# Masks written by ScalarE, gates opened once for ten steps, and a new order of operations in a slot

## The chip, the core and the metric

One core of a Trainium2 chip runs the whole kernel. The time is the device time of one execution in microseconds; lower is better. The engines are named as in the profile: PE (TensorE), ACT (ScalarE), DVE (VectorE), POOL (GpSimd) and SP (SyncE, which issues the transfers). Each works through its own queue in order and waits on semaphores of the others.

## The reference, cut to what matters

An LSTM over 1024 tokens (batch 2, width 256) feeds six layers, each of local attention and a gated feed-forward block:

```python
def step(carry, xw_t):                       # LSTM; xW = x @ Wx + b for all tokens
    a = xw_t + prev_h @ Wh
    i, f, o, g = sigmoid, sigmoid, sigmoid, tanh of the four quarters of a
    next_c = f * prev_c + i * g
    next_h = o * jnp.tanh(next_c)
for i in range(6):
    x = attn_layer(shift_tokens(x), ...) + x  # 16 heads of 64, windows of 64 tokens
    x = ffn_layer(shift_tokens(x), ...) + x   # layer norm, W1, a * gelu(gate), W2
# in attn_layer: q, k normalised, scaled and rotated; then per window
sim = einsum(bq, bk2) * 8                     # a query sees its own window and the one before
sim = where((it < jb) | (it > jb + w) | (jb == -1), -max, sim)
attn = softmax(sim, -1)
```

The output is x plus the result, in float32.

## The kernel before, in words

**Two stages.** `lstm_stage` makes the products x @ Wx and runs the first 136 steps of the recurrence. `layer_stage` then takes the 1024 tokens as 8 chunks of 128, with 6 layers and 2 batch rows: 96 tiles, each of them one *slot*. In the slots of chunks 0 to 6 the recurrence goes on beside the layers: 11 steps in a slot, 10 and 8 in the two slots of a chunk's last layer, 896 in all. The 12 slots of the last chunk have none.

**A slot** is written out by hand, once for each engine. It works on tile x (attention from the scores on, then feed-forward) and on the following tile y (its q, k, v). At the end of each engine's `slot` a list of calls gives the order in that engine's queue; before the change the same list serves slots with and without steps. `Count.wait` (L63) makes an engine wait for the n-th signal of a kind.

**A step** (L176 to L240). PE starts the bank `gates` with a bf16 identity matmul of the 48 columns `xwp` (the token's input product in three bf16 parts, L178), adds 16 matmuls with the first part of h (L182, after the signal `h_hi`) and 32 with all three (L190, after `h_parts`). DVE sums the parts (`gate_sum`, L205), ACT takes the tanh of all gates (L197), DVE makes `uv` (L211) and the new cell (L215), ACT its tanh (L201), DVE h in bf16 (`h_hi`, L220), in float32 (L224), and the second and third bf16 part (L228, L231, L235). Then PE can start the next step. In the lists, `h0_part` is L178 and L182, `h_parts` L190.

**The three parts of the inputs** come from DVE: SP loads eleven rows of input products into `xw32` (`load_steps`), `split_steps` (L1305 to L1318) splits them with four operations a slot, called as `next_steps`.

**Scores** (`scores`, L920 to L946; half h = 0, 1, so q = 0 to 3 of four heads each). For each half PE first writes the mask into the two banks `st` with four bf16 matmuls of an identity with a 128-wide mask (L934: `start=True`, one for each half of rows and of partitions), then adds q k^T (L944, 32 matmuls of 64x64). It waits for the turned q and k, and for half 0 also until the banks are free of the feed-forward block before (`act_gel` 6 and `dve_mul` 6 with `back=1`). ACT makes the exponentials straight out of the bank with the accumulated sum (`exp`, L1186), DVE the row maxima before (`row_max`, `row_bias`) and the division after (`row_inv`, `row_scale`).

**The rest of a slot.** On PE: `qkv` (L905), `turn_p`, `values`, `wo_first`, `wo_last`, `turn_stream` (L1004, x into rows in bank `st[1]` columns 0 and 1), `turn_back` (L1012), `w1_gate`, `w1_val` (L1017), `w2_first`, `w2_last` (L1044, L1052), `turn_qk` (L917). On ACT: `square`, `raw_copy`, `take_v`, `take_turned`, `take_p`, `take_o`, `normalised`, `gelu`, most of them 128x512 copies out of PSUM (L1135). On DVE: `rot_mul` (L1361), `rot_sum`, `rot_floor`, `fin_add` (L1375), `fin_scale` (L1387), `add_attention` (L1417), `stats`, `aggr`, `var`, `standardise` (L1438), `mult` (L1450), `add_ffn`. On POOL: `turn` (L793, the swapped halves of q and k, two for each of c = 0 to 3), `norm` (L801, a power), `v_copy`, `rstd` (L848), copies of edges.

Of the kernel before, what the change touches and what calls it, by code (L numbers as in the profile page):

```python
# [6 lines left out]
BF16 = mybir.dt.bfloat16  # L7
# [4 lines left out]
P = 128  # L12
# [29 lines left out]
STEPS = LEAD + (CHUNKS - 1) * TILE  # L42
PAD = 24
assert 2 * (DEPTH - 1) * SLOTS + sum(LAST_SLOTS) == TILE and LEAD % UNROLL == 0 and STEPS + SLOTS <= SEQ + PAD

# [26 lines left out]
class Lstm:  # L72
# [165 lines left out]
def build_program(nc, x_cols, h0_cols, Wx, Wh, b_cols, Wqkv, qk_scales, Wo, W1, W2, layer_vecs, rotary, masks, identity, out):  # L238
    with ExitStack() as ctx:
# [17 lines left out]
        mask3 = sb("mask3", [P, 3, TILE], BF16)  # L257
        cst_in, sc_in = sem("cst_in"), sem("sc_in")
        tables = (rot, scales, mask3, rotary, qk_scales, masks, cst_in, sc_in)
# [11 lines left out]
def lstm_stage(nc, sb0, sem0, lstm, x_cols, h0_cols, Wx, Wh, b_cols, layer_vecs, identity, ident, ident16, vecs, wqkv, Wqkv, wq_in, weights, tables,  # L271
               xw_dram, k_dram, v_dram):

    with ExitStack() as ctx:
# [50 lines left out]
        rot, scales, mask3, rotary, qk_scales, masks, cst_in, sc_in = tables  # L325
# [7 lines left out]
        def _(sp):  # L333
# [15 lines left out]
            sp.dma_start(mask3[:, :, :], masks).then_inc(cst_in, 16)  # L349
# [113 lines left out]
def layer_stage(nc, sb0, sem0, lstm, x_cols, tables, ident, ident16, vecs, wqkv_, Wqkv, wq_in, weights, xw_dram, k_dram, v_dram, out):  # L463


    with ExitStack() as ctx:
# [20 lines left out]
        xwp = sb("xwp", [P, 2, SLOTS, XWC], BF16)  # L487
        xw32 = sb("xw32", [P, 2, SLOTS, XW32])
        xw_rest = sb("xw_rest", [P, SLOTS, XW32])

        rot, scales, mask3, rotary, qk_scales, masks, cst_in, sc_in = tables
        rotl = sb("rotl", [P, BATCH, 4, DHEAD])
        mask_first = sb("mask_first", [P, 1, TILE], BF16)
# [40 lines left out]
        xw_in = [sem("xw_in0"), sem("xw_in1")]  # L534
        xw_chain, xw_parts = sem("xw_chain"), [sem("xw_parts0"), sem("xw_parts1")]
# [8 lines left out]
        act_st = Count(sem("act_st"), 4)  # L544
        pe_pt = Count(sem("pe_pt"), 7)
# [71 lines left out]

        def first_step(c, l, k, last):
            return c * TILE + (l * (2 * SLOTS) + (LEAD + k * (LAST_SLOTS[0] if last else SLOTS)))
# [29 lines left out]
        def _(sp):  # L649
# [35 lines left out]
            def load_steps(n, step0):  # L685
                passed()
                sp.dma_start(xw32[:, n, :, :].rearrange("p t n -> p (t n)"),
                             xw_dram[:, bass.ds(step0 * XW32, SLOTS * XW32)]).then_inc(xw_in[n], 16)
# [4 lines left out]
            def slot(x, y, steps, last, final, next_l, next_first):  # L693
                if steps.n:
                    if x.k:
                        sp.wait_ge(xw_parts[0], x.it + 1)
                    elif x.it:
                        sp.wait_ge(xw_parts[1], x.it)
                    load_steps((x.k + 1) % 2, next_first)
# [26 lines left out]
            load_steps(0, LEAD)  # L726
# [9 lines left out]
            def layer(c, l, it, recur):  # L736
                n = SLOTS if recur else 0
                slot(Tile(it, 0, c, l), Tile(it, 1, c, l), Steps(first_step(c, l, 0, False), n), False, False, l + 1, first_step(c, l, 1, False))
                slot(Tile(it, 1, c, l), Tile(it, 2, c, l + 1), Steps(first_step(c, l, 1, False), n), False, False, l + 1, first_step(c, l, 2, False))

            def last_layer(c, it, recur):
                l, n = DEPTH - 1, 1 if recur else 0
                slot(Tile(it, 0, c, l), Tile(it, 1, c, l), Steps(first_step(c, l, 0, True), n), True, not recur, 0, first_step(c, l, 1, True))
                slot(Tile(it, 1, c, l), Tile(it, 2, c + 1, 0) if recur else None, Steps(first_step(c, l, 1, True), n), True, not recur, 0,
                     first_step(c + 1, 0, 0, False))
# [11 lines left out]
        def _(pool):  # L757
# [21 lines left out]
            def slot(x, y, steps, last, final):  # L779
# [70 lines left out]
                rot_table(x)  # L850
                turn(y, 0, 0)
                edge_a(x)
                edge_b(x)
                turn(y, 0, 1)
                norm(y, 0)
                turn(y, 1, 0)
                turn(y, 1, 1)
                turn(y, 2, 0)
                turn(y, 2, 1)
                norm(y, 1)  # L860
                v_copy(y, 4)
                rstd(x)
                turn(y, 3, 0)
                turn(y, 3, 1)
                norm(y, 2)
                norm(y, 3)
                edge_b_keep(x)
                v_copy(y, 5)
# [4 lines left out]
        def _(pe):  # L873
# [6 lines left out]
            def slot(x, y, steps, last, final):  # L880
                def h0_part():
                    t, i = steps.next("h0_part")
                    if t is not None:
                        if i == 0:
                            pe.wait_ge(xw_parts[x.k], x.it + 1)
                        lstm.pe_first(nc, pe, t, gates, ident16, xwp[:, x.k, i, :])

                def h_parts():
                    t, i = steps.next("h_parts")
                    if t is not None:  # L890
                        lstm.pe_rest(nc, pe, t, gates)
# [29 lines left out]
                def scores(x, h):  # L921
                    act_tt.wait(pe, x, 2 * h + 2)
                    if h == 0:
                        pe.wait_ge(k_in[x.b], x.it * 16 + 16)
                        act_gel.wait(pe, x, 6, back=1)
                        dve_mul.wait(pe, x, 6, back=1)
                    else:
                        act_st.wait(pe, x, 2)
                    pe.sem_inc(pe_passed, 1)
                    for w in range(2):  # L930
                        rows = mask_first[:, :, :] if w == 0 else mask3[:, 1:2, :]
                        for p in range(2):
                            lo = DHEAD * p
                            nc.tensor.matmul(st[p][w * WINDOW:(w + 1) * WINDOW, :].rearrange("p (g n) -> p g n", g=HG),  # L934
                                             ident16[lo:lo + WINDOW, lo:lo + WINDOW], rows[lo:lo + WINDOW, :, :].broadcast_to([WINDOW, HG, TILE]),
                                             start=True, stop=False, skip_group_check=True)
# [62 lines left out]
                def turn_stream(x):  # L999
# [3 lines left out]
                    for k in range(KT):  # L1003
                        last_ins = nc.tensor.transpose(columns(st[1], k), shifted(xb, x.b, k), ident[:, :])  # L1004
# [17 lines left out]
                def w1_gate(x, j):  # L1022
# [5 lines left out]
                    pe_gate.inc(w1_rows(bank, at, FULL + j, j in (0, 4)))  # L1028
# [27 lines left out]
                scores(x, 0)  # L1056
                qkv(y, 0, 1)
                h0_part()
                h_parts()
                qkv(y, 0, 0)  # L1060
                qkv(y, 1, 1)
                qkv(y, 1, 0)
                h0_part()
                h_parts()
                qkv(y, 2, 1)
                qkv(y, 2, 0)
                turn_p(x, 0)
                scores(x, 1)
                h0_part()
                h_parts()  # L1070
                qkv(y, 3, 1)
                qkv(y, 3, 0)
                turn_p(x, 1)
                qkv(y, 4, 1)
                h0_part()
                h_parts()
                qkv(y, 4, 0)
                values(x, 0)
                turn_p(x, 2)
                h0_part()  # L1080
                h_parts()
                turn_p(x, 3)
                wo_first(x, 0)
                values(x, 1)
# [626 lines left out]
```

## Time and profile before

| | |
|---|---|
| median of 3 runs | 4850.72 us (4850.06 to 4851.27) |
| the profiled execution's own time | 4852.31 us |
| its span, first to last instruction | 4850.5 us |
| mean granted TensorE clock | 0.955 |
| instructions | 190813 |

The span is what the rows below divide; the 1.8 us around it are in the execution's own time alone. In a row of the lists of groups stand line, engine, operation, what it writes and reads, shape and count, then busy time and the mean of one in ns, and the idle time before. In rows in order of time stand the start in us, how long the merged run of instructions took, engine, line, operation and count, and in brackets idle time before it with what ended it. Matmuls are pipelined: the next one starts before the last one ends, so starts are compared with starts.

### The profile page before, as it was taken

What the parts mean: (1) busy time and instruction counts of PE and PEld (TensorE: products, weight loads), DVE (VectorE), ACT (ScalarE), POOL (GpSimd) and SP (SyncE); (2) the same over time, 40 slices, a digit from 0 to 9 for tenths busy, and PEclk for the clock granted to TensorE, in tenths of its full rate; (3) what the DMA queues carried; (4) which work ended last, traced back from release to release, by engine and by line L of the source; (5) the groups of instructions that cost most, each with busy time, mean ns of one, the idle gap of its engine ahead of it and who ended that gap; (6) DMA issues with size and microseconds to landing.
All of it is one profiled execution on the core that took longest, in us unless ns stands there. A gap on an engine that the chain in (4) does not pass through costs nothing.

```text
span 4850.5 us, 190813 instructions
## 1 busy us (share of the span) xinstructions
PE 4632.9 (96%) x79648; PEld 3776.0 (78%) x79648; DVE 3301.2 (68%) x13417; ACT 2636.4 (54%) x8224; POOL 1719.6 (35%) x1979
## 2 busy tenths in 40 slices
PE   8998999999999999999999999999999999999887
PEld 8996777778777787777878777777777778776666
DVE  4445677777777777777777777777777777776554
ACT  2223555555555555555555555555555555556665
POOL 0002333433334333343433333343333433334442
PEclk5556999999999999999999999999999999999999
DMA  4001323223322422332232333233323323323341
GB/s 163 29 20 47 89 85 116 90 88 105 105 89 88 126 85 80 107 114 82 86 124 81 93 116 98 81 99 116 89 82 116 101 80 97 113 89 120 102 140 51
DMA packets 313074, 458.59 MB, mean 95 GB/s; under 512 B 213408, under 2 KB 240672, under 8 KB 298912
## 3 DMA queue, kind: packets, MB, share of 16 engines
q1 hardware_dynamic: 312224, 446.52, 29.7%
q8 instruction: 624, 10.22, 0.9%
q14 instruction: 226, 1.85, 0.1%
HBM read 380.26 MB, written 66.19 MB: 92 GB/s over the span
## 4 chain that ended last, share of the span: by engine, by line
PE 60%; DVE 15%; issue 8%; POOL 4%; ACT 4%; POOLq 0%; DVEq 0%; ACTq 0%
PE mm L905 14%; PE gates L190 13%; PE st L1017 7%; PE gates L182 6%; PE pt L1044 4%; PE st L944 3%; PE tt L917 3%; PE pt L958 3%; DVE qk L1375 3%; DVE qk L1361 3%; POOL va L808 2%; PE pt L1052 2%; DVE pr L1411 2%; PE dd L974 2%; PE st L986 2%
## 5 line engine op out<-in xcount | busy, mean ns | idle before, releaser
L793 POOL TENSOR_TENSOR turned<-raw,rotl 128x256 f32<-128x256 f32 x768 | 713.1, 943 | 1550.9 <-ACT raw L1135 1255.6
L905 PE MATMUL mm<-wqkv,xa 128*128 128x512 f32 x2304 | 1151.8, 611 | 8.1 <-ACT raw L1135 3.9
L190 PE MATMUL gates<-hp,whp 128*128 128x6 bf16 x28672 | 847.8, 165 | 21.8 <-DVE hp L235 21.8
L190 PEld LDWEIGHTS gates<-hp,whp 128*128 128x128 bf16 x28672 | 790.1, 96 | 43.0 <-DVE hp L235 29.1
L1186 ACT ACTIVATE pr<-st,nb,qn 128x128 f32<-128x128 f32 x1536 | 688.3, 464 | 12.7 <-DVE nb L1399 11.8
L197 ACT ACTIVATE state<-gsum 128x16 f32<-128x16 f32 x896 | 195.5, 218 | 886.2 <-DVE gsum L205 879.1
L182 PEld LDWEIGHTS gates<-hp,whp 128*128 128x128 bf16 x14336 | 423.7, 96 | 191.1 <-DVE hp L220 102.8
L905 PEld LDWEIGHTS mm<-wqkv,xa 128*128 128x128 f32 x2304 | 379.0, 190 | 233.9 <-issue 222.0
L182 PE MATMUL gates<-hp,whp 128*128 128x2 bf16 x14336 | 484.7, 163 | 72.0 <-DVE hp L220 72.0
L205 DVE TENSOR_REDUCE gsum<-gates 128x16 f32<-128x48 f32 x896 | 183.4, 205 | 499.6 <-PE gates L190 496.7
L801 POOL TENSOR_TENSOR qn<-ss,power 128x8 f32<-128x8 f32 x192 | 321.3, 1673 | 491.4 <-DVE ss L1370 482.2
L201 ACT ACTIVATE tcell<-state 128x4 f32<-128x4 f32 x896 | 184.8, 206 | 478.8 <-DVE state L215 478.8
L801 POOL TENSOR_TENSOR kn<-ss,power 128x8 f32<-128x8 f32 x192 | 321.3, 1674 | 196.8 <-DVE ss L1370 196.8
L1017 PE MATMUL st<-xnT,w 128*128 128x128 f32 x2688 | 344.9, 282 | 11.3 <-ACT xnT L1135 11.3
L1135 ACT ACTIVATE pT<-pt 128x512 f32<-128x512 f32 x384 | 228.9, 596 | 188.6 <-PE pt L958 187.4
L1017 PEld LDWEIGHTS st<-xnT,w 128*128 128x128 f32 x2688 | 315.6, 193 | 14.2 <-issue 7.2
L1186 ACT ACTIVATION_READ_ACCUMULATOR pr<-st,nb,qn 128x1 f32 x1536 | 326.3, 212 | 0.0
L1375 DVE TENSOR_TENSOR qk<-qk,turned 128x512 f32<-128x512 f32 x384 | 324.6, 866 | 1.5 <-POOL turned L793 1.5
L220 DVE SCALAR_TENSOR_TENSOR hp<-state,tcell 128x4 bf16<-128x4 f32 x896 | 153.8, 172 | 242.1 <-ACT tcell L201 240.7
L1361 DVE TENSOR_TENSOR qk<-raw,rotl 128x512 f32<-128x512 f32 x384 | 276.3, 722 | 43.5 <-ACT raw L1135 43.5
L1411 DVE TENSOR_TENSOR pr<-pr,rden 128x512 f32<-128x512 f32 x384 | 300.4, 782 | 7.0
L958 PEld LDWEIGHTS pt<-ident,pr 128*128 128x128 f32 x1536 | 176.3, 141 | 132.4 <-issue 94.4
(127 smaller groups left out, 9593.2 us busy)
## 6 DMA issues: line engine op xcount, KB each, us to landing
wqkv<-in_Wqkv SPq DMA_DIRECT2D x288, 512.0 KB, 4.4
w<-in_W SPq DMA_DIRECT2D x48, 1408.0 KB, 6.1
wo<-in_Wo SPq DMA_DIRECT2D x48, 1024.0 KB, 4.9
w<-in_W SPq DMA_DIRECT2D x48, 768.0 KB, 4.6
kT<-k_windows SPq DMA_DIRECT2D x96, 256.0 KB, 5.6
va<-v_windows SPq DMA_DIRECT2D x96, 256.0 KB, 5.6
k_windows<-kT SPq DMA_DIRECT2D x96, 256.0 KB, 4.1
v_windows<-vb SPq DMA_DIRECT2D x96, 256.0 KB, 4.6
```

Of the source, the lines that this page charges most:

```text
L182: nc.tensor.matmul(g[:, m * PARTS * BATCH:m * PARTS * BATCH + BATCH], self.whp[:, 2, k, m * P:(m + 1) * P], self.hp[:, k, 0, :], start=Fal ...
L190: last = nc.tensor.matmul(g[:, m * PARTS * BATCH:(m + 1) * PARTS * BATCH], self.whp[:, p, k, m * P:(m + 1) * P], self.hp[:, k, :, :].rearr ...
L793: ins = nc.gpsimd.tensor_tensor(dst[:, :, a, :], src[:, :, 1 - a, :], tab[:, :, a, :].broadcast_to([P, 8, HALF]), ALU.mult)
L801: norm_in.inc(nc.gpsimd.tensor_tensor(qn[:, y.b, hs] if c % 2 == 0 else kn[:, hs], ss[:, y.b, c, :], power[:, 0:8], ALU.pow))
L905: ins = nc.tensor.matmul(mm[c % 2][:, :], shifted(xa, y.b, k), wqkv[:, c, k, :], start=(k == 1), stop=(k == 0))
L958: last_ins = nc.tensor.transpose(columns(pt, n), pr[:, q, n * TILE:(n + 1) * TILE], ident[:, :])
L1017: last_ins = nc.tensor.matmul(columns(bank, at), w1[:, k, tile * P:(tile + 1) * P], xnT[:, k, :], start=(starts and k == 0), stop=(k == KT ...
L1135: return nc.scalar.activation(dst, src, ACT.Identity, **kw)
L1186: ins = nc.scalar.activation(pr[:, q, n * TILE:(n + 1) * TILE], columns(st[q % 2], n), ACT.Exp, bias=nb[:, at:at + 1], scale=qn[:, x.b, he ...
L1361: nc.vector.tensor_tensor(heads(qk[:, c, :]), heads(raw[:, c, :]), tab.broadcast_to([P, 8, DHEAD]), ALU.mult)
L1375: ins = nc.vector.tensor_tensor(qk[:, c, :], qk[:, c, :], turned[:, c % 2, :], ALU.add)
L1411: pr_in.inc(nc.vector.tensor_tensor(dst, dst, rden[:, HG * q:HG * q + HG].rearrange("p (h o) -> p h o", o=1).broadcast_to([P, HG, TILE]), ...
```

## The change

1. **Masks.** The masks become float32, two tiles (for chunk 0 and for later ones). ACT copies one into a score bank (`mask_seed`, four in a slot: q = 0 and 1 for the following tile near the end of a slot, q = 2 and 3 in the tile's own slot). The four mask matmuls of each half go; the score matmuls add onto what ACT wrote, since the bank's written marks stay set: two float32 matmuls in PE's prologue set them, `turn_stream` moves to columns 2 and 3 of `st[1]`, and the first gate matmul there no longer starts the bank.
2. **Gates.** One float32 identity matmul writes the inputs of ten steps (160 columns) into the bank `gates`, at every tenth step (`pe_inputs`); each step then uses its own 48 columns of the bank. The split into three parts on DVE goes (`split_steps`, `next_steps`), and SP loads groups of ten steps two groups ahead into four buffers.
3. **Order.** The lists of PE, ACT, DVE and POOL are new, with one for slots with steps and one for slots without.

```diff
-    def pe_first(self, nc, pe, t, g, ident16, xw_t):
+    def pe_inputs(self, nc, pe, t, g, ident, xw):
         pe.wait_ge(self.gates_summed, t)
-        nc.tensor.matmul(g[:, 0:XWC], ident16[:, :], xw_t, start=True, stop=False, skip_group_check=True)
+        return nc.tensor.matmul(g[:, 0:GROUP * XWC].rearrange("p (n q b) -> p n q b", q=PARTS, b=BATCH)[:, :, 0, :], ident[:, :],
+                                xw.rearrange("p s (m b) -> p (s m) b", b=BATCH), start=True, stop=False, skip_group_check=True)
+
+    def pe_first(self, nc, pe, t, g):
         pe.wait_ge(self.h_hi, t + 1)
...
+                        if (t - LEAD) % GROUP == 0:
+                            n = (t - LEAD) // GROUP
+                            pe.wait_ge(xw_in[n % XBUF], n // XBUF * 16 + 16)
+                            lstm.pe_inputs(nc, pe, t, gates, ident, xw32[:, n % XBUF, :, :]).then_inc(xw_taken, 1)
+                        lstm.pe_first(nc, pe, t, at_step(t))
...
                     if h == 0:
                         pe.wait_ge(k_in[x.b], x.it * 16 + 16)
-                        act_gel.wait(pe, x, 6, back=1)
-                        dve_mul.wait(pe, x, 6, back=1)
-                    else:
-                        act_st.wait(pe, x, 2)
+                    act_mask.wait(pe, x, 2 * h + 2)
                     pe.sem_inc(pe_passed, 1)
-                    for w in range(2):
-                        rows = mask_first[:, :, :] if w == 0 else mask3[:, 1:2, :]
-                        for p in range(2):
...
+                def mask_seed(x, q):
+                    if q == 0:
+                        act_gel.wait(act, x, 4, back=1)
+                    elif q == 1:
+                        dve_mul.wait(act, x, 6, back=1)
+                    else:
+                        act_st.wait(act, x, q - 1)
+                    n = 1 if x.c else 0
+                    act_mask.inc(copy(st[q % 2][:, :].rearrange("p (g n) -> p g n", g=HG), mask2[:, n:n + 1, :].broadcast_to([P, HG, TILE])))
```

The new lists for a slot with steps, in words (S1 to S11 are the steps; on PE a step is `h0_part` and `h_parts`; on ACT G and C are the tanh of the gates and of the cell; on DVE the eight calls of a step are left out except where something stands inside them):

- PE: scores 0, S1, qkv 0 and 1, S2, turn_p 0, qkv 2, scores 1, turn_p 1, S3, values 0, qkv 3, S4, half of qkv 4, wo_first 0, turn_p 2, the other half, S5, turn_p 3, wo_first 1, values 1, S6, wo_last 0 and 1, turn_qk 0, S7 with turn_stream between its two parts, half of qkv 5, turn_qk 1, the other half, turn_back, S8, w1_gate 0 to 4, S9, w1_gate 5, w1_val 4, 0 to 3, S10, turn_qk 2, w2_first 0 and 1, w2_last 0, S11, w2_last 1, turn_qk 3.
- ACT: exp 0 (first of four), G1, the other three, square 0, C1, mask_seed 2, raw_copy 0, exp 1, G2, mask_seed 3, C2, take_p 0, square 1, raw_copy 1, square 2, take_p 1, raw_copy 2, G3, two of exp 2, C3, two more, take_o 0, two of exp 3, G4, one, C4, one, square 3, take_p 2, raw_copy 3, take_v 4, G5, take_p 3, C5, take_o 1, G6, C6, take_turned 0, G7, C7, normalised, G8, C8, take_turned 1, gelu 0 and 1, G9, C9, gelu 2, take_v 5, gelu 3 to 5, G10, C10, take_turned 2, mask_seed 0 and 1 of the following tile, G11, C11, take_turned 3.
- DVE, inside or between steps: row_max 0, row_bias 0 before step 1's gate_sum; row_max 1 before its cell; row_inv 0 after its h; row_bias 1, row_scale 0 before step 2's gate_sum; row_inv 1 before its cell and row_scale 1 after it; rot_mul 0 before its second part of h; row_max 2 and 3; in step 3 row_bias 2 and 3 and rot_mul 1 before uv, rot_mul 2 before h; row_inv 2, row_scale 2, rot_sum 0; in step 4 rot_sum 1 and rot_floor 0 before uv, rot_floor 1 after h; row_inv 3 before the third part of h; fin_add 0, row_scale 3; fin_add 1 before step 5's h; rot_mul 3, fin_scale 1; in step 6 add_attention 0 and 1 after h in float32 and before its second part; rot_sum 2, stats, aggr; in step 7 var before uv, standardise before h; rot_sum 3; rot_floor 3 before step 8's cell, fin_add 2 before its h; fin_add 3 before step 9's cell; mult 0 to 3; mult 4 and 5 before step 10's h; fin_scale 3; add_ffn 0 and 1 before step 11's h.
- POOL: rot_table, edge_a, edge_b, turn 0 and 1, norm 0, half of turn 2, norm 1, the other half, rstd, v_copy 4, norm 2, norm 3, turn 3, v_copy 5, edge_b_keep.

## Rows read from the trace of the kernel before

**Rows 1.** The page, busy time, share of the span and instructions of each engine

```profile
PE 4632.9 (96%) x79648; PEld 3776.0 (78%) x79648; DVE 3301.2 (68%) x13417; ACT 2636.4 (54%) x8224; POOL 1719.6 (35%) x1979
```

**Rows 2.** Busy time (PE PEld DVE ACT POOL), clock, DMA: slots with steps, one, one without

```profile
452.94:4402.03 3949.09, 3832.48 (x68769) 3113.27 (x68768) 2849.05 (x11588) 2237.80 (x7006) 1507.29 (x1722) 1.00 0.32 97
...
2009.27:2056.66 47.39, 46.03 (x837) 37.49 (x837) 33.96 (x142) 26.74 (x84) 17.88 (x20) 1.00 0.21 69
4549.23:4586.06 36.83, 32.33 (x297) 23.26 (x296) 21.17 (x50) 23.21 (x62) 17.65 (x21) 1.00 0.51 155
```

**Rows 3.** PE in order of time, the slot from 2009.27

```profile
2009.27 0.40 PE L934 MATMUL st<-mask_first,ident 64*64 64x512 bf16 x2
...
2009.51 1.04 PE L944 MATMUL st<-kT,qT 64*64 64x128 f32 x32
...
2011.44 0.19 PE L178 MATMUL gates<-xwp,ident 128*128 128x48 bf16 x1
2011.47 0.54 PE L182 MATMUL gates<-hp,whp 128*128 128x2 bf16 x16
...
2012.67 2.82 PE L905 MATMUL mm<-wqkv,xa 128*128 128x512 f32 x6
2015.33 0.19 PE L178 MATMUL gates<-xwp,ident 128*128 128x48 bf16 x1
...
2028.28 0.19 PE L178 MATMUL gates<-xwp,ident 128*128 128x48 bf16 x1
2028.78 0.55 PE L182 MATMUL gates<-hp,whp 128*128 128x2 bf16 x16 [0.31 <-DVE hp L220]
2029.32 0.95 PE L190 MATMUL gates<-hp,whp 128*128 128x6 bf16 x32
...
2039.96 1.02 PE L905 MATMUL mm<-wqkv,xa 128*128 128x512 f32 x2
2041.17 0.41 PE L1012 MATMUL pt<-ident,xn 128*128 128x128 f32 x2 [0.19 <-DVE xn L1438]
...
2041.44 0.54 PE L182 MATMUL gates<-hp,whp 128*128 128x2 bf16 x16
2042.24 0.95 PE L190 MATMUL gates<-hp,whp 128*128 128x6 bf16 x32 [0.26 <-DVE hp L235]
...
2049.45 0.19 PE L178 MATMUL gates<-xwp,ident 128*128 128x48 bf16 x1
2050.23 0.55 PE L182 MATMUL gates<-hp,whp 128*128 128x2 bf16 x16 [0.59 <-DVE hp L220]
```

**Rows 4.** Busy time of each engine (columns as in rows 2), from the last turned k on ACT

```profile
2009.84:2018.26 8.42, 8.42 (x138) 5.24 (x131) 5.18 (x23) 7.07 (x25) 2.69 (x5) 1.00 0.28 64
```

**Rows 5.** ACT in order of time, two 128x512 operations one after another

```profile
2019.49 0.59 ACT L1155 ACTIVATE sq<-mm 128x512 f32<-128x512 f32 x1
2019.96 0.60 ACT L1135 ACTIVATE raw<-mm 128x512 f32<-128x512 f32 x1
```

**Rows 6.** DVE in order of time, from the gate sum to h

```profile
2051.76 0.21 DVE L205 TENSOR_REDUCE gsum<-gates 128x16 f32<-128x48 f32 x1
...
2053.02 0.16 DVE L220 SCALAR_TENSOR_TENSOR hp<-state,tcell 128x4 bf16<-128x4 f32 x1
```

**Rows 7.** DVE in order of time, the same operations beside a turn and apart

```profile
2026.14 1.10 DVE L1411 TENSOR_TENSOR pr<-pr,rden 128x512 f32<-128x512 f32 x1
...
2029.38 0.69 DVE L1411 TENSOR_TENSOR pr<-pr,rden 128x512 f32<-128x512 f32 x1
...
2045.00 0.68 DVE L1375 TENSOR_TENSOR qk<-qk,turned 128x512 f32<-128x512 f32 x1
...
2047.88 1.58 DVE L1375 TENSOR_TENSOR qk<-qk,turned 128x512 f32<-128x512 f32 x1
```

**Rows 8.** PE in order of time, the slot without steps from 4549.23

```profile
4565.52 0.65 PE L958 MATMUL pt<-ident,pr 128*128 128x128 f32 x4 [0.95 <-DVE pr L1411]
...
4576.24 3.36 PE L1017 MATMUL st<-xnT,w 128*128 128x128 f32 x28 [0.99 <-ACT xnT L1135]
```

More of the change, by code:

```diff
@@ L42 @@
 STEPS = LEAD + (CHUNKS - 1) * TILE
+GROUP = 10
+GROUPS = -(-(STEPS - LEAD) // GROUP)
+XBUF = 4
 PAD = 24
[L44 removed]
+assert 2 * (DEPTH - 1) * SLOTS + sum(LAST_SLOTS) == TILE and LEAD % UNROLL == 0 and LEAD + GROUPS * GROUP <= SEQ + PAD and GROUP * GM * PARTS * BATCH <= 512
 class Tile:
@@ L848, in rstd @@
                     rstd_in.inc(nc.gpsimd.tensor_tensor(rsd[:, :], mv[:, 1:2], power[:, 0:1], ALU.pow))
[L850 to L868, printed above, removed]
+                if steps.n:
+                    rot_table(x)
+                    edge_a(x)
+                    edge_b(x)
+                    turn(y, 0, 0)
+                    turn(y, 0, 1)
+                    turn(y, 1, 0)
+                    turn(y, 1, 1)
+                    norm(y, 0)
+                    turn(y, 2, 0)
+                    norm(y, 1)
+                    turn(y, 2, 1)
+                    rstd(x)
+                    v_copy(y, 4)
+                    norm(y, 2)
+                    norm(y, 3)
+                    turn(y, 3, 0)
+                    turn(y, 3, 1)
+                    v_copy(y, 5)
+                    edge_b_keep(x)
+                else:
+                    rot_table(x)
+                    turn(y, 0, 0)
+                    turn(y, 0, 1)
+                    turn(y, 1, 0)
+                    edge_a(x)
+                    norm(y, 0)
+                    turn(y, 1, 1)
+                    turn(y, 2, 0)
+                    norm(y, 1)
+                    edge_b(x)
+                    rstd(x)
+                    turn(y, 2, 1)
+                    edge_b_keep(x)
+                    norm(y, 2)
+                    turn(y, 3, 0)
+                    turn(y, 3, 1)
+                    norm(y, 3)
+                    v_copy(y, 4)
+                    v_copy(y, 5)
             passes(pool, slot, prologue)
@@ L1072, in slot @@
[L1072 to L1084, printed above, removed]
-                turn_qk(y, 0)
-                h0_part()
-                h_parts()
-                wo_first(x, 1)
-                wo_last(x, 0)
@@ L1126, in _, with prologue @@
+            def prologue():
+                for p in range(2):
+                    ins = nc.tensor.matmul(st[p][:, :].rearrange("p (g n) -> p g n", g=HG), ident[:, :],
+                                           ident[:, :].rearrange("p (o n) -> p o n", o=1).broadcast_to([P, HG, TILE]), start=True, stop=True)
+                ins.then_inc(bits_set, 1)
+            passes(pe, slot, prologue)
         @block.scalar
@@ L1336, in one, with gate_sum @@
                         f(nc, dve, t, *a)
-                def gate_sum(): one("gate_sum", lstm.dve_sum, gates)
+                def gate_sum():
+                    t, i = steps.next("gate_sum")
+                    if t is not None:
+                        lstm.dve_sum(nc, dve, t, at_step(t))
                 def uv(): one("uv", lstm.dve_uv)
@@ L1640, in band_masks @@
     none = np.full((WINDOW, WINDOW), MASKED)
-    m = np.stack([np.concatenate(p, 1) for p in ((own, none), (before, own), (own, before))], 1)
-    return np.concatenate([m, m], 0)
+    early, late = (own, none), (own, before)
+    return np.stack([np.concatenate([np.concatenate(first, 1), np.concatenate((before, own), 1)], 0) for first in (early, late)], 1)
 def kernel(x, cond_1024, L0_cond_Wx, L0_cond_Wh, L0_cond_b, L0_ffn_Wqkv, L0_ffn_q_scale, L0_ffn_k_scale, L0_ffn_Wo,
            L0_ffn_ln_g, L0_ffn_ln_b, L0_ffn_W1, L0_ffn_b1, L0_ffn_W2, L0_ffn_b2):
-    import ml_dtypes
     import numpy as np
@@ L1701 @@
         "layer_vecs": np.swapaxes(vecs, 0, 1),
-        "rotary": rotary_tables(np), "masks": band_masks(np).astype(ml_dtypes.bfloat16), "identity": np.eye(P, dtype=np.float32),
+        "rotary": rotary_tables(np), "masks": band_masks(np).astype(np.float32), "identity": np.eye(P, dtype=np.float32),
     }
```

774 lines of the change are left out of this document (457 added, 317 removed).

## The prediction, made before the change was run

> **What bounds the kernel now.** I read the busy shares first, then the stretches, then one slot on PE in order of time, then the other engines beside it. PE is busy 96% of the span, ACT 54%, DVE 68% [rows 1], so PE is the first suspect; but a busy sum counts matmuls that run side by side twice, and it hides short waits. The 84 slots with recurrent steps take 3949.09 us, 47 us each; a slot without steps takes 36.83 [rows 2]. Nearly all slots of 11 steps last 47.39 to 47.41, so one stands for all. In the slot from 2009.27 I subtract from each start on PE the start before it and compare with what the same block takes elsewhere. Nearly all blocks follow one another; there are three places where they don't [rows 3]:
> - step 5 of the slot: its identity matmul at 2028.28, the next weights at 2028.78 instead of 0.03 later: 0.47 waited for h; then 0.54 to L190 where 0.40 is usual: 0.14. Together 0.61.
> - layer norm: two qkv matmuls from 2039.96 end in a transpose at 2041.17, 1.21 later where two take 0.89 (six take 2.66): about 0.35; then 2041.44 to 2042.24, 0.80 instead of 0.40: 0.40 waiting for the third part of h. Together 0.75.
> - step 10: 2049.45 to 2050.23: 0.75, and the same 0.14 again. Together 0.89.
> That is 2.25 us of true waiting in 47.39; the other 45.14 is PE's own work, with a switch of about 0.08 us wherever float32 follows the bf16 steps. So PE bounds the slot, and the order of the queues costs 5% of it.
>
> **Masks.** The four mask matmuls of a score half start together and the scores follow 0.24 us later [rows 3]: they lie in four corners of the array. By durations, 768 of 0.40, they look like several times more; by starts they cost 2 halves x 96 slots x 0.24 = 46 us. All of it is on PE's path, so **-46**. In their place ACT writes four 128x512 copies a slot. No row shows ACT writing a score bank; its nearest rows are 128x512 copies one after another, 0.47 apart, 0.59 long [rows 5]. I take 0.5: 2 us more on an engine that is busy 26.74 of 47.39 us, and bound the four between nothing on the path (all covered; no gain, for nothing on ACT goes away) and 2 us. PE's score matmuls now wait for the seeds. Seeds 0 and 1 come after the previous slot's gelus and its turned q, before the 11th step's gate tanh; seed 1 adds a wait for DVE's last product, with that tanh, the cell tanh and the last turned k queued behind it. DVE has that product about 1.4 us after the tenth step's gates and ACT reaches the seed about 2.2 after, so nothing waits. Seeds 2 and 3 follow ACT's own exps; scores(1) come over 4 us after seed 2 could start.
>
> **Identity matmul.** The bf16 one costs PE 0.03 (2011.44 to 2011.47), 896 times: 27 us, less where PE waits anyway. The new one is float32 over 160 columns, 90 times. A float32 product is two passes; 512 columns take 2.66/6 = 0.443 a pass [rows 3], so 160 take 0.14 a pass and an opening 0.28 to 0.36 with a switch. 90 x 0.3 = 27 us: **the two cancel**. Bounds: 0.14 (one pass only) to 0.8 us (a strided write at a third of the rate), or +14 to -45 us over the run. Its wait for the earlier gate sum is the old one, and for its rows the transfer was issued 20 steps ahead; SP's queue issues 90 transfers of ten steps for 85 of eleven, and its waits on DVE's splitting are replaced by one that lies two groups back: nothing. DVE loses the splitting, about 1.3 us a slot, ahead of exactly the reciprocal and scaling on which step 5 waited.
>
> **The new order.** From a step's last gate matmul to h on PE takes at least 1.5 us: the sum starts 0.04 after, h follows 1.26 later (2051.76 to 2053.02 [rows 6]), and the matmuls 0.21 after that. PE must have that much other work between two steps. Counting blocks by their rows, the gaps were 1.9 to 5 us and become: 2.1 before the first step, then 3.5, 3.9, 2.9, 3.2, 2.6, 2.4, 2.7, 2.4, 2.8, 2.9. None is below 1.5; the shortest old one (16 matmuls of values, before step 10) gets longer. Then what DVE and ACT put inside a chain must fit the rest:
> - steps 1 and 2, ACT: from the last turned k of the slot before to the eighth exp ACT is busy 7.07 of 8.42 us [rows 4]; the same work and two seeds are 8.1 in the new stretch of 8.4, up to the cell tanh of step 2. The cell tanh of step 1 comes 2.3 us after its gates, h reaches PE at 2.8, PE wants it at 3.4. In step 2 four exps delay the gate tanh by 0.4 and a row scaling sits before h: h at 2.3, PE at 3.7. Covered by 0.6 and 1.4.
> - step 5: a fin_add sits before h, but p, Wo and values follow; covered by 0.8.
> - step 6: the second part of h is now queued behind both attention additions, which wait for the last Wo product; and the stream transposes stand between PE's two halves of step 7. These are late by 0.1 to 0.2.
> - layer norm: stats, variance and standardising run in step 7 while PE has two whole qkv pieces and a turn; xn is there about 0.7 before the transposes. The 0.75 goes.
> - step 9: the turned halves on POOL end about when its gates do, so fin_add(3) hardly waits for them; covered by 0.3 to 0.8. The 0.89 ahead of step 10 goes.
> POOL's queue: the edge copies now precede the turns (their inputs are a slot old), rstd follows turn(2,1) and precedes the v copy and two powers. Nothing there is late by this count. Of the two steps whose halves float32 work parts, one is left: one switch less, 0.08 a slot.
>
> **DVE against POOL.** Beside a turn on POOL a row scaling took 1.10 us and one fin_add 1.58; elsewhere in the slot the same two take 0.69 and 0.68 [rows 7]. The Trainium skill, SBUF — State Buffer, "Who interferes with whom", says that a DVE operation with two SBUF inputs and a GpSimd one that reads SBUF exclude each other for a whole instruction. The trace agrees, with 0.4 and 0.9 us for the two; by the rule a new order moves these meetings and does not end them. From the rows I give such meetings 0.4 us a slot: the first row scaling now meets the first turn, and p's first transpose is due right behind it on PE.
>
> **The sum.** New waiting: 0.2 + 0.4 = 0.6 in place of 2.25, so 84 x 1.65 = 139 us. Switches 84 x 0.08 = 7. In the 12 slots without steps the chain of the layer norm is covered by a turn moved into it (0.45 of a wait of 0.99), and a qkv piece now stands between p's last two transposes, where 0.95 was waited (0.45 of it) [rows 8]: 12 x 0.9 = 11. 46 + 27 - 27 + 139 + 7 + 11 = 203. The profiled execution took 4852.3 (span 4850.5 and 1.8 around it), 1.6 above the median of the runs: 4852 - 203 = **4650 us**. The first bf16 stage is unchanged.
>
> **Rivals.** *Waits move rather than go* (B): some 130 operations are reordered, and a late one I put at nothing, above all ACT's full first fifth and DVE against POOL, makes a wait as long as the old. For it: DVE and ACT are in order and each slack above is under 1.5 us. Against: the gaps on PE are longer. If all 2.25 comes back: 4852 - 46 - 7 = 4799; half way some 4740. *Nothing waits at all* (C): 84 x 2.25 + 46 + 7 and 12 x 2 for the other slots is 266: 4586. *ACT becomes the bound* (D), the slower one: seeds 2 and 3 stand ahead of four exps, the tanh of step 2 and PE's transposes, in a stretch with 0.3 us of ACT idle. Longer seeds by x each put h of step 2 late by 2x - 1.5. The gain of 2.4 us a slot is gone at x = 2, a seed of 2.5 us; at 2.8 each it is 84 x 0.6 over 4850, 4900. Against it: 0.59 for every copy of that size. Sharing the bank with PE is the only reason for more. *DVE keeps meeting POOL* (E): eight turns a slot; if three of them hold up a chain by 0.5 us each (the range of [rows 7] is 0.4 to 0.9), with nothing to hide it, 1.5 us in place of my 0.4, 84 x 1.1 more: 4742, the middle of B. It is the rule of the Trainium skill's SBUF — State Buffer named above. That the change does not do what it says I exclude: the masks and bf16 matmuls are deleted outright.
>
> **Chances.** Forecast (4600 to 4700) 0.60; B and E together (4700 to 4840) 0.25; C 0.06; D 0.09. Range 4590 to 4775: it leaves out D and the far end of B. About 0.2% is what a measurement of this kernel can tell. Faster 0.88, same 0.03 (end of B), slower 0.09.
>
> **What would show it.** Right: slots of 45.2 us (and 35.4 without steps); no wait over 0.3 ahead of L182 in steps 5 and 9; scores starting straight after the turned k; seeds of 0.5 to 0.6; about 90 openings of 0.3. Wrong: seeds over 1 us, a wait on PE for them, gaps ahead of L182 summing above 1.2 us a slot, or h's second part late in step 7.

## The result, and the profile after

The changed kernel takes 4595.99 us (median of 4 runs, 4595.18 to 4596.94) where the kernel before took 4851.0 in the same session: ratio 0.9474 [0.9458, 0.949]. The gain is 255 us where 203 were worked out. It lies in the range, 6 above its fast end and 54 below the forecast; the forecast's own bracket of 4600 to 4700 misses it by 4.

The chain that ended last in the kernel before, by engine:

```profile
PE 60%; DVE 15%; issue 8%; POOL 4%; ACT 4%; POOLq 0%; DVEq 0%; ACTq 0%
```

The page of the kernel after, busy time of each engine and the same chain:

```profile
PE 4503.6 (98%) x78168; PEld 3745.5 (82%) x78168; DVE 2990.6 (65%) x13077; ACT 2845.8 (62%) x8600; POOL 1568.6 (34%) x1979
...
PE 80%; issue 3%; POOL 3%; ACT 2%; DVE 2%; POOLq 0%; DVEq 0%; ACTq 0%
```

PE's share rises from 96 to 98% although it has 1480 instructions fewer [rows 1]; 80% of the chain is now on PE, where it was 60%.

The windows of the kernel after (span, then busy time of PE, PEld, DVE, ACT and POOL, granted clock, share and GB/s of the transfers): the 84 slots with steps, one of 11 steps, one without steps.

```profile
452.27:4162.50 3710.23, 3702.97 (x67381) 3084.91 (x67380) 2551.61 (x11252) 2427.46 (x7336) 1371.60 (x1724) 1.00 0.34 103
1915.42:1959.83 44.41, 44.41 (x819) 37.14 (x818) 30.61 (x137) 29.00 (x88) 16.15 (x20) 1.00 0.23 73
4303.53:4338.83 35.30, 32.05 (x290) 22.84 (x289) 20.15 (x48) 24.85 (x67) 16.40 (x21) 1.00 0.55 164
```

Against [rows 2] the slots with steps give 3949.09 - 3710.23 = 239 us, 47.39 to 44.41 each in those of 11 steps; the 12 without give 1.5 each. In the usual slot PE is busy for all of its 44.41 us, where it had 1.36 idle before.

PE in order of time, that slot, the places of [rows 3]: its start (scores straight after the turned k), step 5, the opening ahead of step 6, the layer norm with step 8, step 10.

```profile
1914.89 0.60 PE L948 MATMUL tt<-ident,qk 128*128 128x128 f32 x4
1915.42 1.10 PE L965 MATMUL st<-kT,qT 64*64 64x128 f32 x32
1916.46 0.55 PE L189 MATMUL gates<-hp,whp 128*128 128x2 bf16 x16
...
1934.71 0.54 PE L189 MATMUL gates<-hp,whp 128*128 128x2 bf16 x16
1935.12 0.94 PE L197 MATMUL gates<-hp,whp 128*128 128x6 bf16 x32
...
1938.46 0.54 PE L182 MATMUL gates<-xw,ident 128*128 128x160 f32 x2
1938.83 0.54 PE L189 MATMUL gates<-hp,whp 128*128 128x2 bf16 x16
...
1946.04 0.38 PE L1033 MATMUL pt<-ident,xn 128*128 128x128 f32 x2
1946.26 0.54 PE L189 MATMUL gates<-hp,whp 128*128 128x2 bf16 x16
1946.67 0.94 PE L197 MATMUL gates<-hp,whp 128*128 128x6 bf16 x32
...
1951.96 1.95 PE L1038 MATMUL dd<-xnT,w 128*128 128x128 f32 x16
1953.75 0.54 PE L189 MATMUL gates<-hp,whp 128*128 128x2 bf16 x16
1954.15 0.94 PE L197 MATMUL gates<-hp,whp 128*128 128x6 bf16 x32
```

In steps 5, 8 and 10 the weights' first matmul follows the block ahead, and L197 starts 0.40 after L189: no wait. The score block starts 0.53 after four transposes, which is 0.09 more than they take.

PE's longest waits by releaser, first the kernel before (total us, times, longest):

```profile
PE gates L182 <- DVE hp L220: 72.0, 161, 0.6
PE gates L190 <- DVE hp L235: 21.8, 84, 0.3
PE pt L1012 <- DVE xn L1438: 20.5, 96, 2.3
```

and the kernel after:

```profile
PE pt L1065 <- DVE u L1565: 17.3, 19, 1.3
PE pt L1033 <- DVE xn L1553: 7.7, 12, 2.3
```

No line for h in the slots is left in the list (one of 7.7 us belongs to the first 136 steps, which the change leaves alone). What is left comes 12 or 19 times: in the 12 slots without steps, and in the seven last slots of a chunk, with 8 steps. This view shows less than was lost before, because a matmul's modelled end covers part of a wait. Counted from start to start on PE, waits in the 84 slots went from 193 us to some 11. Of these, 7 are a wait of 0.99 ahead of W2 in the seven slots of 8 steps, which the kernel before has too, and 3 are the first slot's.

### The profile page after: what moved, and what is told of

Its sections match the earlier page's. It is cut to its first block, busy times and chain, and to the rows that moved or that the text cites. A ratio compares the mean times of both kernels' runs of the same rounds, so it can differ in the third digit from the quotient of the medians.

```text
span 4594.5 us, 187731 instructions
## 1 busy us (share of the span) xinstructions
PE 4503.6 (98%) x78168; PEld 3745.5 (82%) x78168; DVE 2990.6 (65%) x13077; ACT 2845.8 (62%) x8600; POOL 1568.6 (34%) x1979
## 4 chain that ended last, share of the span: by engine, by line
PE 80%; issue 3%; POOL 3%; ACT 2%; DVE 2%; POOLq 0%; DVEq 0%; ACTq 0%
PE mm L936 20%; PE gates L197 15%; PE gates L189 7%; PE st L1038 6%; PE st L965 4%; PE pt L1065 4%; PE dd L995 4%; PE pt L979 4%; PE dd L1038 3%; PE tt L948 3%; PE st L1015 3%; PE st L1007 3%; PE pt L1073 2%; ACT pr L1260 1%; POOL kn L809 1%
## 5 line engine op out<-in xcount | busy, mean ns | idle before, releaser
L936 PE MATMUL mm<-wqkv,xa 128*128 128x512 f32 x2304 | 1132.7, 608 | 0.2 <-DVE xa L1438 0.2
L197 PE MATMUL gates<-hp,whp 128*128 128x6 bf16 x28672 | 844.0, 165 | 0.0
L801 POOL TENSOR_TENSOR turned<-raw,rotl 128x256 f32<-128x256 f32 x768 | 593.8, 788 | 730.7 <-ACT raw L1209 443.5
L197 PEld LDWEIGHTS gates<-hp,whp 128*128 128x128 bf16 x28672 | 780.4, 96 | 5.0
L189 PEld LDWEIGHTS gates<-hp,whp 128*128 128x128 bf16 x14336 | 478.6, 96 | 156.8 <-issue 123.5
L189 PE MATMUL gates<-hp,whp 128*128 128x2 bf16 x14336 | 487.1, 163 | 0.0
L809 POOL TENSOR_TENSOR kn<-ss,power 128x8 f32<-128x8 f32 x192 | 361.1, 1881 | 85.6 <-DVE ss L1485 85.6
L1490 DVE TENSOR_TENSOR qk<-qk,turned 128x512 f32<-128x512 f32 x384 | 269.9, 703 | 64.9 <-POOL turned L801 64.1
L218 DVE SCALAR_TENSOR_TENSOR uv<-state 128x8 f32<-128x8 f32 x896 | 161.2, 180 | 214.5 <-ACT state L204 214.5
L227 DVE SCALAR_TENSOR_TENSOR hp<-state,tcell 128x4 bf16<-128x4 f32 x896 | 186.3, 208 | 170.4 <-ACT tcell L208 170.4
L1507 DVE TENSOR_REDUCE mx<-st 128x4 f32<-128x512 f32 x384 | 256.7, 687 | 52.7 <-PE st L965 52.5
L1476 DVE TENSOR_TENSOR qk<-raw,rotl 128x512 f32<-128x512 f32 x384 | 265.0, 690 | 5.8 <-ACT raw L1209 5.2
```

The costliest lines, as they stand in the source:

```text
L197: last = nc.tensor.matmul(g[:, m * PARTS * BATCH:(m + 1) * PARTS * BATCH], self.whp[:, p, k, m * P:(m + 1) * P], self.hp[:, k, :, :].rearr ...
L801: ins = nc.gpsimd.tensor_tensor(dst[:, :, a, :], src[:, :, 1 - a, :], tab[:, :, a, :].broadcast_to([P, 8, HALF]), ALU.mult)
L809: norm_in.inc(nc.gpsimd.tensor_tensor(qn[:, y.b, hs] if c % 2 == 0 else kn[:, hs], ss[:, y.b, c, :], power[:, 0:8], ALU.pow))
L936: ins = nc.tensor.matmul(mm[c % 2][:, :], shifted(xa, y.b, k), wqkv[:, c, k, :], start=(k == 1), stop=(k == 0))
L1476: nc.vector.tensor_tensor(heads(qk[:, c, :]), heads(raw[:, c, :]), tab.broadcast_to([P, 8, DHEAD]), ALU.mult)
L1490: ins = nc.vector.tensor_tensor(qk[:, c, :], qk[:, c, :], turned[:, c % 2, :], ALU.add)
```

## The experiments

Each was compared with the kernel before on its own chip (4849.6 to 4851.2, so the chips agree within 2 us). A gain or loss against the kernel after is the difference to 4596.0. The intervals reach some 8 us to either side, so differences of 7 to 12 us rest on what the traces count, not on the times alone.

**The order alone, on the kernel before**, and its counterpart, **the old order with the seeds and openings**:

```diff
  # order alone: masks by PE, bf16 identity each step, lists of after
- rot_table(x); turn(y, 0, 0); edge_a(x); edge_b(x); turn(y, 0, 1); ...
+ rot_table(x); edge_a(x); edge_b(x); turn(y, 0, 0); turn(y, 0, 1); ...
  # old order: all of the change, lists of before; on ACT
  exp(x, 0, 3)
+ mask_seed(x, 2)
  exp(x, 1, 3); cell_tanh()
+ mask_seed(x, 3)
```

> The kernel before with nothing but the new lists (and the float32 transposes in columns 2 and 3). Theory W: 4851 less 84 x 2.3 of waits, about 20 of switches and 11 in the slots without steps: 4620 to 4645. Rival D: the splitting keeps the waits, 4700 or more.

> Masks by ACT and openings for ten steps, but the old lists for all engines. Theory W: the masks' 40 us and, with the splitting gone, the 0.61 ahead of step 5 at most: 4760 to 4812, with the waits in the layer norm and ahead of step 10 still there. Rival D: most of the 2.3 us of waiting goes with DVE's work: under 4700.

Order alone: 4636.6 us, ratio 0.9557 [0.9541, 0.9573]: 215 of the 255 us, as the theory had it. The old order with everything else: 4906.2, ratio 1.0113 [1.0096, 1.013], so 1.1% **slower** than the kernel before, and far outside both expectations. PE's waits in the old order with seeds and openings:

```profile
PE gates L189 <- DVE hp L227: 69.2, 143, 0.7
PE st L944 <- issue: 68.0, 97, 1.4
PE gates L197 <- DVE hp L242: 22.2, 77, 0.3
```

The old waits are all there (the one ahead of step 5 too, which the expectation let go with the splitting), and there is a new one ahead of the scores. Its origin, ACT and then PE in order of time in one slot of that kernel:

```profile
2035.13 0.20 ACT L208 ACTIVATE tcell<-state 128x4 f32<-128x4 f32 x1
2035.28 0.60 ACT L1141 ACTIVATE st<-mask 128x512 f32<-128x512 f32 x1
```

```profile
2034.74 0.60 PE L958 MATMUL pt<-ident,pr 128*128 128x128 f32 x4
2035.98 1.10 PE L944 MATMUL st<-kT,qT 64*64 64x128 f32 x32 [0.64 <-issue]
```

Four transposes take 0.44, and scores that wait for nothing start 0.53 after their start; here it is 1.24, because seed 3 stands on ACT behind eight exps and a cell tanh and ends at 2035.88. That is 0.71 in a slot. In the new order seed 3 stands behind the same eight exps, but ahead of the cell tanh, and PE has a qkv piece of 1.8 us between the transposes and the scores: the seed ends at 1923.76 and the scores start at 1924.67. The slots without steps lose 0.9 each in the old order. So a seed costs nothing only where ACT reaches it before PE does.

**Masks back on PE**, in the new order (PE writes them with four bf16 matmuls a half; no seeds):

```diff
- mask_seed(x, 2)
+ nc.tensor.matmul(st[p][...], ident16[...], mask3[...], start=True, stop=False)
```

> Theory W (waits: PE's own work bounds the slot; the new order took away the 2.3 us a slot in which PE waited; masks cost PE their starts): 96 slots x 2 x 0.24, less the 0.05 by which a score block now starts later, so 35 to 46 us more than the changed kernel, 4631 to 4642; no new waits on PE. Rival M (masks cost PE what their records last): 78 to 156 us more. Rival A (ACT's seeds hold PE up somewhere): less than 30 us more, since ACT loses 2 us a slot.

4629.4 us, ratio 0.9541 [0.9525, 0.9557]: +33, just under what was expected. By the time alone rival A (less than 30) is not out; PE in order of time, a second half of that kernel, shows what the masks cost:

```profile
1936.66 0.40 PE L965 MATMUL st<-mask_first,ident 64*64 64x512 bf16 x2
1936.90 1.04 PE L975 MATMUL st<-kT,qT 64*64 64x128 f32 x32
1937.88 0.66 PE L989 MATMUL pt<-ident,pr 128*128 128x128 f32 x4
```

The scores come 0.24 after the masks, as forecast. But behind the masks the block of scores takes 0.98 to the next start, and in the kernel after 1.04 (1915.42 to 1916.46), while four transposes are followed 0.53 after their start by the masks in the one and by the scores in the other. So a half gains 0.18, and 192 x 0.18 = 34; ACT's seeds hold nothing up.

With the order alone (4636.6) it closes a square: from order alone, openings give 7 and seeds then 33; **the split back**, the fourth corner, gives the other way round.

```diff
- nc.tensor.matmul(g[:, 0:GROUP * XWC]..., ident[:, :], xw...)
+ nc.tensor.matmul(g[:, 0:XWC], ident16[:, :], xw_t, start=True, stop=False, ...)
+ next_steps()      # DVE's four splitting operations, once a slot
```

> Theory W: 896 bf16 identities of 0.03 come back and 90 float32 openings of 0.30 go, DVE's splitting fits into the slack of step 4: 4596 within 8 us. Rival D (the waits went because DVE no longer splits the inputs): a wait of some 0.6 us returns in step 4 or 5, 84 x 0.6 = 50 us more, 4646, up to 4690. Rival M (the identities cost their records, 168 us): 140 us more.

4606.6, ratio 0.9497 [0.9481, 0.9513]: +11, just outside the 8 that were allowed, so seeds are worth 30 there and openings 11. On PE identities and openings cost the same, as forecast; what is lost stands ahead of p's last four transposes, behind step 5. PE and DVE in order of time in that kernel:

```profile
1982.76 0.94 PE L193 MATMUL gates<-hp,whp 128*128 128x6 bf16 x32
1982.92 0.68 DVE L1544 TENSOR_TENSOR pr<-pr,rden 128x512 f32<-128x512 f32 x1
1983.66 0.66 PE L972 MATMUL pt<-ident,pr 128*128 128x128 f32 x4
```

The transposes start 0.90 after L193, where 0.80 is usual, because the row scaling of p, behind DVE's extra work, ends at 1983.60. That is 84 x 0.105 = 9; with a few slots that lose 0.4 it is 10.6 us, and the order alone has the same 10.6. That DVE's relief was worth 50 us, the rival, is out.

**Openings with the old order, masks on PE:**

> The old lists with bf16 masks on PE, and only the openings for ten steps. Theory W: openings and bf16 identities cancel, the three waits stay: 4840 to 4860. Then the seeds are what made the old lists slower by 50 to 60 us (4906). Rival D: the wait ahead of step 5 goes with DVE's splitting, 4790 to 4810.

4879.6, ratio 1.0062 [1.0046, 1.0077]: 30 slower than the kernel before on that chip (4849.6), and outside both expectations. The wait ahead of step 5 stays (0.52 and 0.13) with no splitting on DVE, so the splitting had not caused it. What is new: most slots of 11 steps take 47.25 to 47.5, but 16 slots take some 1.6 more. Windows of this kernel (as above), a stretch ahead of such a loss and two around it, then PE in order of time:

```profile
1300.00:1304.00 4.00, 3.70 (x69) 3.50 (x67) 1.98 (x4) 1.91 (x7) 3.00 (x4) 1.00 0.00 0
1304.00:1310.00 6.00, 5.65 (x86) 5.52 (x87) 3.79 (x20) 1.73 (x6) 0.00 (x0) 0.72 0.67 244
1306.70:1310.10 3.40, 3.40 (x31) 3.34 (x31) 1.56 (x9) 0.80 (x2) 0.00 (x0) 0.50 0.61 249
```

```profile
1304.35 0.55 PE L189 MATMUL gates<-hp,whp 128*128 128x2 bf16 x16 [0.65 <-DVE hp L227]
...
1306.18 3.15 PE L1054 MATMUL pt<-u,w 128*128 128x128 f32 x16
1309.12 0.61 PE L189 MATMUL gates<-hp,whp 128*128 128x2 bf16 x16
```

The 16 W2 matmuls take 2.94 from start to start, against 1.79 in the kernel after: for 3.4 us the granted clock is at the lower of its two levels (1.2 of 2.4 GHz), some 1.6 us lost each of 16 times, 26 in all. Without them, by this estimate, it would be some 4854, inside the theory's 4840 to 4860. All 16 times the clock falls after PE's wait ahead of step 10; the kernel before has that wait in the same slots and shows no such fall between its start and its end. What decides was not settled. Behind its first slots the old order with seeds has seven such falls, seeds written twice two and the order alone one; the kernel after has none.

**Each seed written twice**, in the kernel after:

```diff
- act_mask.inc(copy(st[q % 2][...], mask2[...]))
+ for _ in range(2):
+     ins = copy(st[q % 2][...], mask2[...])
+ act_mask.inc(ins)
```

> Every seed is written twice, one after the other, so ACT works 2.2 us more in a slot. In the trace of the changed kernel ACT stands idle 1.4 us behind seeds 0 and 1 and has 1.2 us of slack behind seeds 2 and 3. Theory W: nothing to 0.5 us a slot, and 1.1 in the 12 slots without steps, where ACT is full: 4600 to 4655. Rival A (ACT's seeds are on the path): 84 x 2.2 more, 4780.

4656.1, ratio 0.9599 [0.9584, 0.9614]: +60, one above the upper end for covered seeds. PE waits 0.45 in a usual slot, and in one place, and the 12 slots without steps lose 1.26 each, 15 of the 60; the longest wait of that kernel:

```profile
PE st L965 <- issue: 45.1, 89, 2.0
```

It is the second half's scores that wait, for seed 3, not h of step 2 as the prediction's ACT rival had it. So single seeds are covered in the new order, but not by another 0.5 us each: of the four extra copies, some 2 us a slot, 0.45 reach PE.

**Groups of five steps** (twice as many openings of half the width):

```diff
-GROUP = 10
+GROUP = 5
-XBUF = 4
+XBUF = 8
```

> An opening writes five steps instead of ten: 80 columns, 180 openings for 90. By the prediction's price (two passes of 0.84 ns a column, and about 0.1 of a switch) 90 more openings of half the columns are 90 x 0.2 to 0.3 less 90 x 0.14 for the shorter ones: 5 to 25 us more, 4600 to 4622. If weights loads and not columns set an opening's time, 90 x 0.3: 27 more.

4608.5, ratio 0.9509 [0.9496, 0.9522]: +12, as expected. From start to start an opening of 80 columns costs 0.18 and one of 160 costs 0.27, so 180 x 0.18 - 90 x 0.27 = 8; read as a line through the two widths, 0.09 of it is paid for each opening however wide.

**A longer chain:** one more DVE reduction in every step, ahead of the new cell.

```diff
  def uv():
      lstm.dve_uv(nc, dve, t)
+     nc.vector.tensor_reduce(idle[:, :], heads(rot[:, 0, :]), AX_X, ALU.add)
```

> One more VectorE reduction (128x256 to 128x8, about 0.3 us) stands in every chain of a step, between the sum of the gates and the new cell; its result goes nowhere. Working theory, by the slack of each step in the kernel after (the time that PE's next step starts later than its operands are there): steps 1, 6 and 7 have less than 0.3 (0.25, 0.13 and 0.02 us ahead of the third part), the others 0.30 or more, so 0.05 + 0.17 + 0.28 = 0.5 us of new waits a slot, 84 x 0.5 = 42: about 4638 (4615 to 4660). Rival, every chain has ample cover: 4596. Rival, every chain sets the pace of its step: 896 x 0.3 = 270, 4866.

4615.5, ratio 0.952 [0.9504, 0.9536]: +19, between "ample" and the theory's 42, inside its range by a hair. By the starts a chain got 0.21 longer, not 0.3, as the reduction overlaps its neighbours. Two waits came: 0.08 to 0.10 for the third part in step 6 (cover 0.13) and 0.14 in step 10; together 0.25 in a slot, 21 us. Step 7, counted at 0.28, lost nothing: its third part is queued on DVE behind the attention additions, which wait for PE's own Wo product, so it moves with PE. And step 10, whose h had 0.49 of cover and its third part 0.35, lost all of both: DVE in order of time, step 9 of the kernel after and then of this one.

```profile
2258.13 0.21 DVE L212 TENSOR_REDUCE gsum<-gates 128x16 f32<-128x48 f32 x1 [1.44 <-PE gates L197]
2258.62 0.35 DVE L218 SCALAR_TENSOR_TENSOR uv<-state 128x8 f32<-128x8 f32 x1 [0.28 <-ACT state L204]
2258.97 0.69 DVE L1490 TENSOR_TENSOR qk<-qk,turned 128x512 f32<-128x512 f32 x1
2260.01 0.16 DVE L227 SCALAR_TENSOR_TENSOR hp<-state,tcell 128x4 bf16<-128x4 f32 x1 [0.27 <-ACT tcell L208]
```

```profile
2266.29 0.21 DVE L212 TENSOR_REDUCE gsum<-gates 128x16 f32<-128x48 f32 x1 [1.17 <-PE gates L197]
2266.78 0.61 DVE L218 SCALAR_TENSOR_TENSOR uv<-state 128x8 f32<-128x8 f32 x1 [0.28 <-ACT state L204]
...
2268.67 0.16 DVE L227 SCALAR_TENSOR_TENSOR hp<-state,tcell 128x4 bf16<-128x4 f32 x1 [0.27 <-ACT tcell L208]
```

uv takes 0.35 and here 0.61 where it usually takes 0.17. It runs while POOL turns two halves (2257.53 to 2258.94 in the kernel after, 2265.97 to 2267.37 here) and ends when POOL does. The chain from sum to h lasts 1.88 and 2.38, against 1.26 in [rows 6].

**A shorter gap:** PE's last W1 gate and first W1 value tile go back between the halves of step 9, as before the change.

```diff
  w1_gate(x, 4)
  h0_part()
+ w1_gate(x, 5)
+ w1_val(x, 4)
  h_parts()
- w1_gate(x, 5)
- w1_val(x, 4)
  w1_val(x, 0)
```

> PE's two W1 tiles ahead of step 10 go back to where the old order had them, between the halves of step 9, so that 16 matmuls (1.87 us) are left to cover the chain of step 9. Working theory, the length of PE's own work between two steps is what took the waits away: the wait ahead of step 10 comes back, 0.41 us for h and 0.14 for the third part, and a switch of 0.08: 84 x 0.63 = 53, about 4649 (4630 to 4660). Rival, the old wait came from the additions and POOL's turning beside that chain, not from the length of PE's work: the switch alone, 4600 to 4605.

4623.6, ratio 0.9534 [0.9518, 0.955]: +28, half of what was expected, and not the switch alone. The usual slot is 0.37 longer: 0.14 for h, 0.13 for the third part and 0.08 for the switch. DVE in order of time in step 9 of this kernel tells why it isn't 0.63:

```profile
2270.63 0.21 DVE L212 TENSOR_REDUCE gsum<-gates 128x16 f32<-128x48 f32 x1 [2.42 <-PE gates L197]
2271.12 0.17 DVE L218 SCALAR_TENSOR_TENSOR uv<-state 128x8 f32<-128x8 f32 x1 [0.28 <-ACT state L204]
...
2272.24 0.16 DVE L227 SCALAR_TENSOR_TENSOR hp<-state,tcell 128x4 bf16<-128x4 f32 x1 [0.27 <-ACT tcell L208]
```

Its chain starts later, when POOL's turn is over, and lasts 1.61 instead of 1.88. So the 0.89 of the kernel before [rows 3] did not come from PE's short work between the steps alone: with the short gap and the rest of the new order 0.27 is left of it. The rows offer the other part, a turned half that kept an addition of that chain for 1.58 [rows 7]; no run puts that meeting back by itself.

**A further order**, to see whether the account of what is left holds: PE turns p(2) straight behind step 4; in slots without steps PE's values stand ahead of the last W1 gates, ACT has four exps ahead of the square and copies p(1) two exps earlier.

> The changed kernel with three lists mended: without steps, PE makes the first four value tiles before the last gates (the 1.1 us in which it waits ahead of W2), ACT makes the first four exps without a square between (0.5 us) and takes p 1 two exps earlier (up to 0.5); with steps, p 2 is turned straight behind step 4 (0.05). Theory W: 12 x 1.1 + 12 x 0.5 + 0 to 6 + 4 = 23 to 29 us less, 4567 to 4573. If the slots without steps are bound by ACT: 10 less.

4583.9, ratio 0.9452 [0.944, 0.9465]: it beats both kernels, by 12 over the change: half of what the theory expected, and near the rival's 10. Slots with steps lose the 0.05 as meant, slots without steps go from 35.2 to 34.5. There the wait of 1.1 ahead of W2 goes, but the 0.49 gained ahead of p's first transposes is lost again ahead of the second half's scores, which wait for seed 3 on ACT, and 0.46 gained ahead of the values with 0.72 ahead of p's third transposes, which wait for the row scaling. By these waits the slots are held by ACT's exps and seeds and by the row scaling behind them, not by PE's order alone. In the list of PE's waits of this kernel:

```profile
PE pt L1065 <- DVE u L1565: 6.0, 7, 0.9
PE st L965 <- issue: 6.0, 12, 0.8
```

## Why the prediction was right, and what it sized wrongly

**Right:** PE bounds the slot, and the waits for h and for the layer norm are what the order removes. Order alone gives 215 us and changes no arithmetic (forecast 139 + 7 + 11 = 157). The 239 us of the slots with steps add up from starts on PE: 182 of waits, some 32 of masks and some 25 of switches. In the slots without steps the change saves 1.5 us each, 16 to 17 us in all, where mask and waits were put at 0.5 and 0.9: 17. The openings cost 0.27 (forecast 0.3) and cancel the bf16 identities on PE, 26.8 us against 27.1 in the order alone. A seed lasts 0.58 to 0.60, as a row of ACT in the kernel after shows:

```profile
1920.26 0.59 ACT L1209 ACTIVATE st<-mask 128x512 f32<-128x512 f32 x1
```

**The term that failed: "new waiting: 0.2 + 0.4 = 0.6 in place of 2.25".** A usual slot has no wait that the starts show (0.07 more than usual ahead of the values is hardly one, as their copy had ended 0.48 before). Over all 84 slots 182 us of waiting went where 139 were forecast: 43 of the 54 us of the miss. The outcome is nearest to the rival in which nothing waits, at 4586, to which 0.06 was given.

- The 0.2 was for h's second part behind the attention additions. It is there, but costs nothing: PE's L197 of step 7 starts 0.07 after the third part ends, where a matmul that waits starts 0.05 after its operand, so 0.02 are left. So the cover was just enough, and the longer chain above did not undo it, as both sides wait for PE's Wo product.
- The 0.4 was for DVE meeting POOL. The meetings did not only move, they became fewer. Mean of the additions of turned halves on DVE, in the groups of before and then of after:

```profile
L1375 DVE TENSOR_TENSOR qk<-qk,turned 128x512 f32<-128x512 f32 x384 | 324.6, 866 | 1.5 <-POOL turned L793 1.5
```

```profile
L1490 DVE TENSOR_TENSOR qk<-qk,turned 128x512 f32<-128x512 f32 x384 | 269.9, 703 | 64.9 <-POOL turned L801 64.1
```

In the 84 slots alone the mean goes from 890 to 687 ns, which is the length without a meeting. (The 64 us for which DVE waits for POOL lie in the slots without steps and in the seven of 8 steps.) Counted over all DVE operations of these slots against their own usual length, some 270 us of stretching became some 75, and five or six stretched operations in a slot became two: uv of step 9 in most slots and, in every slot, h itself in step 6, here beside a turn on POOL from 1937.34 to 1938.14:

```profile
1937.47 0.69 DVE L227 SCALAR_TENSOR_TENSOR hp<-state,tcell 128x4 bf16<-128x4 f32 x1
```

The Trainium skill, SBUF — State Buffer, "Who interferes with whom", has a DVE operation with two SBUF inputs and a GpSimd one that reads SBUF shut each other out. The trace agrees: 0.35 and 0.61 for uv and 0.69 for h where 0.17 is usual. That a new order moves these meetings "and does not end them" was the prediction's own addition, and most of them did end. What one costs is decided by the cover of its chain: with these two in place, the third part of h still comes 0.13 ahead of PE in step 6 (where no opening stands there) and 0.35 ahead in step 10. The row scaling that was to meet the first turn takes its usual 0.69 in every slot.

**Two smaller terms.** The masks were put at -46; the 0.24 goes, but the block of scores without masks takes 0.06 longer, so seeds bring 30 to 33. The switches were put at -7; by the starts on PE some 25 us of them go, more than the one switch a slot that was counted. The two errors nearly cancel, which is luck. One rival's figure is off as well: half way between 4650 and 4799 is 4725, not 4740.

**The slower rival** (ACT as the bound) did not happen, but its mechanism is real: in the old order a seed behind eight exps costs PE 0.7 us and the whole is slower than before. Its place was the score bank, not h of step 2. That the openings help by sparing DVE holds for some 10 us in the new order, through the row scaling, and not at all in the old one.

## What to carry to other kernels

When one engine is full and a recurrent chain runs beside it, list for each link how much of that engine's own work lies between the result it gives and the next use, and set it against the chain's length with what the other engines' queues put inside. Where every gap is longer than its chain the waits vanish, and then a longer chain costs nothing until a cover runs out: 0.21 us more in all 11 chains here cost only in two of them. Work moved to an idle engine is free only at a place in its queue that it reaches early: the same seeds gained 30 us in one order and lost 27 in the other (4906.2 against 4879.6), or some 41 by an estimate that leaves out the falls of the clock (16 and 7 of 1.6 us).

## What was not expected of the hardware

- The clock: with the old order and the openings alone it fell to its lower level in 16 slots, each time after a PE wait of some 0.8 us in an otherwise busy stretch. About 1.6 us lost each time is 26 of the 30 us by which that kernel is slower, and more than the wait itself. The kernel before has the same waits and no such fall.
- DVE's 0.17 us operations lasted 0.35, 0.61 and 0.69 beside a turn on POOL, and POOL had 0.32, 0.59 and 0.67 left when they began: the stretch is set by what is left of POOL's operation, not by DVE's own size.
- A float32 block of scores took 1.04 after float32 work and 0.98 behind bf16 masks, so taking the masks away gave 0.18 a half and not their whole 0.24. Why is not shown.
